# A gather-bound recommendation tower: the waits ahead of a tile's gathers, and one load of all gather indices

## The chip, the cores and the metric

The kernel runs on one core of a Trainium2 chip. The metric is the device time of one execution in microseconds. Three executions of the kernel before took 481.92, 482.22 and 482.24 us, so the median is 482.22 us. A profiled execution of the same kernel took 481.57 us.

## The reference

For each of 2048 samples, 26 embedding rows of 128 floats are fetched by index and put behind the sample's own 128-float row, which makes 27 vectors. The dot products of all 351 pairs of them are formed, the sample's own row is appended, and three dense layers follow.

```
e = stack([tbl_f[ids[:, f]] for f in range(26)], axis=1)      # tables of 1000 to 125000 rows
all_emb = concatenate([bottom_output[:, None, :], e], axis=1)  # 2048 x 27 x 128
gram = einsum('bfd,bgd->bfg', all_emb, all_emb)
z = gram[:, TRIU_I, TRIU_J]                                    # 351 pairs
h = concatenate([z, bottom_output], axis=1)                    # 479 columns
h = maximum(h @ W_top1 + b_top1, 0)                            # 512
h = maximum(h @ W_top2 + b_top2, 0)                            # 256
y = h @ W_top3                                                 # 1
```

## The kernel before

The 2048 samples are 16 tiles of 128, two tiles (`t` = 0 and 1) to a block, eight blocks (`b` = 0 to 7).

**Rows by gather.** For 18 of the 26 tables (19 in the last three blocks) GpSimd fetches a tile's rows with one indirect DMA per table into `rows[t]` (L320): the 128 indices stand in one column of `idx[t]`, one per partition. After each gather it writes a `spacer` tile with a memset (L324), which keeps the gathers apart. GpSimd does nothing else until the last pair loads. That makes 294 gathers: ten tiles of 18 and six of 19.

**Rows by one-hot.** The other 8 (7) tables have 1000 rows each. They are loaded whole (`raw`, eight loads, L270), split by ScalarE and VectorE into a high and a low part (L525, L583), and kept. For each block VectorE casts the indices to fp16 (L553, in block 0 L599 and L604), compares them with row numbers to make one-hot matrices (L565), and TensorE multiplies (L364).

**Transposes, pair products, dense layers.** TensorE transposes the gathered rows in six groups to a tile (L350; each group counts `group_done` up by one, as the one-hot groups do, 16 to a block), ScalarE copies them out of PSUM into `feat[t]` (L469, L480), and TensorE then forms the products of all pairs in two units of 16 sample columns (L378; each unit counts `unit_done`). The products read `feat[t]` and not `rows[t]`. VectorE copies them (L576), SP stores them to `scratch` in DRAM and loads them back in another order as `pairs`, and TensorE runs the dense layers a block behind (L393, L407, L418, L424). The order of TensorE's steps is the list `STEPS`; in block 0 it is `FIRST_STEPS`, where the two product units of tile 0 stand after all groups of tile 0 and around the first group of tile 1.

**One buffer per `t`.** `rows[0]` and `rows[1]` are reused by each block. Before the gathers of a tile, GpSimd therefore waits three times (L310 to L313): for the tile's indices to have landed in `idx[t]`, for `group_done` to reach the last transposes of the block before from this buffer (`ROWS_END`: 10 for tile 0, 16 for tile 1), and for `unit_done` to reach the second product unit of that same earlier tile. It then counts up `tile_open`, for which nobody waits.

**SP's queue.** `load_tile` (L235) waits for the same count of `group_done` and then issues two DMAs, the tile's indices (9.5 KB, 76 bytes to a partition) and its 128 samples' own rows (64 KB). SP runs it in order with the stores and loads of pairs and of the one-hot indices. At the start the order is: `load_tile(0, 0)`, the constants, the first one-hot indices, two raw tables, `load_tile(0, 1)`, the other six raw tables, the weights, one-hot indices of block 1, `load_tile(1, 0)`.

The functions that the change touches, with their line numbers:

Of the kernel before, what the change touches and what calls it, by code (L numbers as in the profile page):

```python
# [19 lines left out]
I32 = mybir.dt.int32  # L20
# [3 lines left out]
P = 128  # L24
# [5 lines left out]
TILES = BATCH // P  # L30
TB = 2
# [6 lines left out]
UNITS = Q // UQ  # L38
# [19 lines left out]
TABLE_AT = [f for f in range(NTAB) if f not in PICKED] + PICKED  # L58
X0 = NF - X
FIRST_PICK = [X0, X0 + 1]  # L60
R = max(FIRST_PICK)
# [68 lines left out]
def wait(eng, sem, value):  # L130

    if isinstance(value, int) and value <= 0:
        return
    eng.wait_ge(sem, value)


def tower(nc, bottom, idx_rows, idx_cols, tables, w1p, w1b, b1, w2, b2, w3, consts, out):
    with ExitStack() as ctx:
        def sb(name, shape, dt=F32):
            return ctx.enter_context(nc.sbuf_tensor(name, shape, dt))  # L140

        def sem(name):
            return ctx.enter_context(nc.semaphore(name))
# [11 lines left out]
        raw = sb("raw", [VP, 2, VC, D])  # L155


        idx = [sb(f"idx{t}", [P, R - 1], I32) for t in range(TB)]
        rows = [sb(f"rows{t}", [P, R, D]) for t in range(TB)]
        feat = [sb(f"feat{t}", [P, Q, S, FP]) for t in range(TB)]  # L160

# [24 lines left out]
        part_hi = sem("part_hi")  # L186
        part_lo = sem("part_lo")
        pad_zero = sem("pad_zero")
        idx_in = [sem(f"idx_in{t}") for t in range(TB)]
        bottom_in = [sem(f"bottom_in{t}") for t in range(TB)]  # L190
        ids_in = sem("ids_in")
        gathered = [[sem(f"gathered{t}_{k}") for k in range(NR)] for t in range(TB)]
        tile_open = sem("tile_open")
        spaced = sem("spaced")
        group_done = sem("group_done")
        group_out = sem("group_out")
# [4 lines left out]
        unit_done = sem("unit_done")  # L201
# [13 lines left out]
        def pair_rows_of(scratch_of, c, s):  # L215

            flat = scratch_of[s * FP:(s + 1) * FP, :, :].rearrange("f g q -> (f g) q")
            at = FC * c * (GW + 1) + 1
            return flat[at:at + FC * (GW + 1), :].rearrange("(f g) n -> f g n", g=GW + 1)[:, 0:K, :]

        def load_last_pairs(eng, loads, loaded):

            eng.wait_ge(gram_stored, 2 * 16 * RUNS)
            for c, s in loads:
                eng.dma_start(pairs_last[TB - 1][:, c, s, :], pair_rows_of(scratch_last[TB - 1], c, s))\
                   .then_inc(loaded[c], 16)

        @block.sync
        def _(sp):
            def load_ids(b):  # L230

                wait(sp, ids_fp16, b)
                sp.dma_start(ids32[:, :], idx_cols[b].to_broadcast((P, X * NB))).then_inc(ids_in, 16)

            def load_tile(b, t):  # L235

                T = TB * b + t
                wait(sp, group_done, GROUPS * (b - 1) + ROWS_END[t])
                sp.dma_start(idx[t][:, :], idx_rows[T]).then_inc(idx_in[t], 16)
                sp.dma_start(rows[t][:, 0, :], bottom[T]).then_inc(bottom_in[t], 16)  # L240

            def store_gram(units, gram_of, scratch_of):

                sp.wait_ge(unit_out, units)
                sp.dma_start(scratch_of[:, 0:NF, :], gram_of).then_inc(gram_stored, 16)
                sp.dma_start(scratch_of[:, NF:GW, :], gram_of[:, 0:K, :]).then_inc(gram_stored, 16)

            def load_pairs(run, pairs_of, scratch_of, bottoms, loaded):

                sp.wait_ge(gram_stored, 2 * 16 * (run + 1))  # L250
                wait(sp, bot_done, bottoms)
                for c in range(NC):
                    for s in range(S):
                        sp.dma_start(pairs_of(c, s), pair_rows_of(scratch_of, c, s)).then_inc(loaded[c], 16)

            def store_block(b):
                store_gram(TB * UNITS * (b + 1), gram[:, :, :], scratch[b])

            def load_block(b):

                load_pairs(b, lambda c, s: pairs[:, c, s, :], scratch[b], b + 1, pairs_in)

            def store_y(blocks, samples, runs):
                sp.wait_ge(mlp_out, MLP * runs)
                sp.dma_start(out[:, blocks, samples], y[:, blocks, samples]).then_inc(y_stored, 16)

            def load_raw(n):

                wait(sp, part_lo, n - 1)
                sp.dma_start(raw[:, n % 2, :, :], tables[PICKED[n]].rearrange("(c p) d -> p c d", p=VP))\  # L270
                    .then_inc(raw_in[n % 2], 16)

            load_tile(0, 0)
            sp.dma_start(const[:, :], consts).then_inc(const_in, 16)
            for cols, loaded in zip(FIRST_IDS, (first_ids_in, ids_in)):
                sp.dma_start(ids32[:, cols], idx_cols[0][:, cols].to_broadcast((P, cols.stop - cols.start)))\  # L276
                  .then_inc(loaded, 16)
            load_raw(0)
            load_raw(1)
            load_tile(0, 1)  # L280
            for n in range(2, X):
                load_raw(n)
            for dst, src in ((w1p_sb, w1p), (w1b_sb, w1b), (w2_sb, w2), (w3_sb, w3), (b1_sb, b1), (b2_sb, b2)):
                sp.dma_start(dst[:], src).then_inc(weights_in, 16)
            load_ids(1)
            load_tile(1, 0)
            with sp.Fori(1, BLOCKS - 1) as i:
                load_tile(i, 1)
                store_block(i - 1)
                load_ids(i + 1)  # L290
                load_block(i - 1)
                load_tile(i + 1, 0)
            load_tile(BLOCKS - 1, 1)
            store_block(BLOCKS - 2)
            load_block(BLOCKS - 2)
            for t in range(TB):
                store_gram(TB * UNITS * (BLOCKS - 1) + UNITS * (t + 1), gram_last[:, t, :, :], scratch_last[t])
                if t == 0:
                    load_pairs(BLOCKS - 1, lambda c, s: pairs_last[0][:, c, s, :], scratch_last[0], 0,
                               last_pairs_in[0])  # L300
            load_last_pairs(sp, SP_LOADS, last_pairs_in[1])
            store_y(slice(0, BLOCKS - 1), slice(0, NB), BLOCKS - 1)
            store_y(slice(BLOCKS - 1, BLOCKS), slice(0, P), BLOCKS)
            store_y(slice(BLOCKS - 1, BLOCKS), slice(P, NB), RUNS)
            sp.wait_ge(y_stored, 16 * 3)

        @block.gpsimd
        def _(pool):
            def gather_tile(b, late, t):
                pool.wait_ge(idx_in[t], 16 * (b + 1))  # L310
                wait(pool, group_done, GROUPS * (b - 1) + ROWS_END[t])

                wait(pool, unit_done, UNITS * (TB * (b - 1) + t + 1))  # L313
                pool.sem_inc(tile_open, 1)
                before = TB * (LOADS[1] * (b - LATE) + LOADS[0] * LATE if late else LOADS[0] * b) + LOADS[late] * t
                for k, group in enumerate(ROWS[late]):
                    for j in group:
                        if j == 0:
                            continue
                        pool.indirect_dma_start(  # L320
                            rows[t][:, j, :], None, tables[TABLE_AT[j - 1]],
                            bass.IndirectOffsetOnAxis(ap=idx[t][:, j - 1:j], axis=0)).then_inc(gathered[t][k], 16)
                        wait(pool, spaced, before + j - 1)
                        pool.memset(spacer[:, :], 0.0).then_inc(spaced, 1)  # L324

            def gather_block(b, late):
                for t in range(TB):
                    gather_tile(b, late, t)

            for b in range(BLOCKS):  # L330
                gather_block(b, int(b >= LATE))

            load_last_pairs(pool, POOL_LOADS, last_pairs_pool)
# [316 lines left out]
```

## Time and profile before

| what | value |
|---|---|
| median of 3 runs | 482.22 us (481.92 to 482.24) |
| profiled execution | 481.57 us |
| its span | 479.8 us |
| outside the span | 1.8 us |
| instructions | 13935 |
| moved by DMA | 48.39 MB, mean 101 GB/s |
| TensorE granted clock, mean | 0.875 |

The span runs from the first instruction of the program to the end of the last; the profiled time is 1.8 us more. "Busy" is the time in which an engine executes something other than waits, branches and DMA issues. In lists of groups, the figure behind the bar is the idle time of the engine just before such instructions, with what ended it; "issue" stands for idle time that no recorded event explains.

### The profile page before, as it was taken

The numbers are of one execution on the slowest core, as the hardware profiler recorded it, in microseconds if no ns is written. First come the engines' busy times: TensorE is split into PE (matmuls) and PEld (weight loads), VectorE is DVE, ScalarE is ACT, GpSimd is POOL, SyncE is SP. The second block draws the span as 40 slices with busy tenths as digits, with TensorE's granted clock in tenths as the row PEclk, the third lists the DMA queues.
The fourth block names the chain that finished last, engine by engine and source line by source line (L and its number), as shares of the span: only waits on it lengthen the run. The fifth ranks groups of instructions, "written<-read, shape, count | busy, mean of one in ns | idle before, by whom it ended". The sixth has DMA issues, their size and how long they took to land.

```text
span 479.8 us, 13935 instructions
## 1 busy us (share of the span) xinstructions
PE 344.9 (72%) x5850; PEld 300.9 (63%) x5850; DVE 180.4 (38%) x307; ACT 152.3 (32%) x248; POOL 400.8 (84%) x596
## 2 busy tenths in 40 slices
PE   0654759777879668695869578697679757877577
PEld 0554649765678547684668558675468645756476
DVE  5476176336161804336160804236060621501010
ACT  1233442324234232324234232233323322423312
POOL 6999868888888988888888988888888888888720
PEclk9978697899789979899799878798798978979869
DMA  5444816321272126311272125421273112513210
GB/s 164 141 133 140 275 39 210 107 53 42 79 233 62 38 53 218 99 49 39 78 230 68 38 53 184 133 56 40 56 243 73 44 43 62 171 49 105 56 66 8
DMA packets 40210, 48.39 MB, mean 101 GB/s; under 512 B 21429, under 2 KB 31899, under 8 KB 39281
## 3 DMA queue, kind: packets, MB, share of 16 engines
q1 hardware_dynamic: 30640, 28.59, 18.4%
q0 software_dynamic: 9536, 19.35, 15.3%
q8 instruction: 23, 0.38, 0.3%
q14 instruction: 11, 0.08, 0.0%
HBM read 37.41 MB, written 10.49 MB: 100 GB/s over the span
## 4 chain that ended last, share of the span: by engine, by line
POOL 72%; issue 10%; DMA 9%; PE 5%; ACT 2%; DVE 1%; SPq 1%; POOLq 0%
POOL rows L320 52%; POOL spacer L324 20%; DMA raw<-tbl 9%; PE gram_ps L378 1%; PE mlp_ps L407 1%; DVE parts L583 1%; ACT parts L525 1%; PE mlp_ps L418 1%; PE turn_ps L364 1%; PE mlp_ps L393 1%; DMA rows<-tbl,idx 1%; PE turn_ps L350 0%; ACT h L498 0%; ACT feat L480 0%; SPq L276 0%
## 5 line engine op out<-in xcount | busy, mean ns | idle before, releaser
L320 POOL DMA_INDIRECT rows<-tbl,idx x294 | 289.6, 985 | 55.0 <-issue 49.1
L364 PE MATMUL turn_ps<-onehot,parts 125*128 125x256 f32 x976 | 138.4, 305 | 17.2 <-DVE parts L583 17.2
L364 PEld LDWEIGHTS turn_ps<-onehot,parts 125*128 125x128 f32 x976 | 131.6, 213 | 19.7 <-issue 11.2
L565 DVE TENSOR_SCALAR onehot<-ids,const 125x512 fp32r<-125x512 f16 (+1 forms) x256 | 131.7, 587 | 28.4 <-PE turn_ps L364 27.4
L350 PE MATMUL turn_ps<-const,rows 128*128 128x128 f32 x310 | 56.7, 305 | 101.0 <-DMA rows<-tbl,idx 96.9
L469 ACT ACTIVATE feat<-turn_ps 128x512 f32<-128x512 f32 (+2 forms) x96 | 84.5, 905 | 117.1 <-PE turn_ps L350 117.1
L576 DVE COPY gram<-gram_ps 128x432 f32<-128x432 f32 x32 | 29.3, 919 | 228.3 <-PE gram_ps L378 228.3
L324 POOL MEMSET spacer<- 128x256 f32 x294 | 109.3, 372 | 0.1
L350 PEld LDWEIGHTS turn_ps<-const,rows 128*128 128x128 f32 x310 | 37.8, 152 | 113.4 <-issue 85.1
L378 PEld LDWEIGHTS gram_ps<-feat 128*32 128x32 f32 x4096 | 49.7, 121 | 21.8 <-issue 17.5
L378 PE MATMUL gram_ps<-feat 128*32 128x27 f32 x4096 | 56.0, 206 | 9.8 <-issue 5.4
L480 ACT ACTIVATE feat<-turn_ps 128x256 f32<-128x256 f32 (+1 forms) x64 | 32.9, 616 | 85.6 <-PE turn_ps L364 85.6
L407 PE MATMUL mlp_ps<-pairs,w1p_sb 117*128 117x256 f32 x168 | 38.2, 383 | 1.5 <-issue 1.5
L418 PE MATMUL mlp_ps<-h,w_sb 128*128 128x256 f32 (+1 forms) x144 | 36.4, 415 | 0.5 <-ACT h L498 0.5
L407 PEld LDWEIGHTS mlp_ps<-pairs,w1p_sb 117*128 117x128 f32 x168 | 31.3, 190 | 5.9 <-issue 1.7
L418 PEld LDWEIGHTS mlp_ps<-h,w_sb 128*128 128x128 f32 x144 | 29.7, 228 | 5.4 <-ACT h L498 0.9
L498 ACT ACTIVATE h<-mlp_ps,b_sb 128x256 f32<-128x256 f32 (+1 forms) x36 | 14.0, 448 | 53.0 <-PE mlp_ps L407 52.8
L525 ACT ACTIVATE parts<-raw 125x1024 fp32r<-125x1024 f32 x8 | 8.5, 1057 | 38.2 <-DMA raw<-tbl 38.2
L393 PE MATMUL mlp_ps<-botT,w1b_sb 128*128 128x256 f32 (+1 forms) x72 | 18.0, 402 | 0.4 <-ACT raw L508 0.4
L583 DVE TENSOR_TENSOR parts<-raw,parts 125x1024 fp32r<-125x1024 f32 x8 | 9.8, 1224 | 19.5 <-ACT parts L525 19.5
L393 PEld LDWEIGHTS mlp_ps<-botT,w1b_sb 128*128 128x128 f32 x72 | 14.1, 223 | 2.2 <-issue 0.7
L501 ACT ACTIVATE h<-mlp_ps,b_sb 128x256 f32<-128x256 f32 (+1 forms) x18 | 8.1, 450 | 22.2 <-PE mlp_ps L418 22.2
(17 smaller groups left out, 54.7 us busy)
## 6 DMA issues: line engine op xcount, KB each, us to landing
ids<-idx_cols SPq DMA_DIRECT2D x7, 1024.0 KB
scratch<-gram SPq DMA_DIRECT2D x7, 864.0 KB, 3.8
rows<-tbl,idx POOLq DMA_INDIRECT x294, 2.5
raw<-tbl SPq DMA_DIRECT2D x8, 500.0 KB
scratch<-gram SPq DMA_DIRECT2D x7, 416.0 KB, 4.9
pairs<-scratch SPq DMA_DIRECT2D x84, 29.2 KB
rows<-bottom SPq DMA_DIRECT2D x16, 64.0 KB
scratch_last<-gram SPq DMA_DIRECT2D x2, 432.0 KB, 2.6
```

Source lines behind the costliest of these rows:

```text
L320: pool.indirect_dma_start(rows[t][:, j, :], None, tables[TABLE_AT[j - 1]], bass.IndirectOffsetOnAxis(ap=idx[t][:, j - 1:j], axis=0)).then_ ...
L324: pool.memset(spacer[:, :], 0.0).then_inc(spaced, 1)
L350: last = pe.transpose(turn_ps[:, n % RING, a, :], rows[t][:, j, :], ident)
L364: last = pe.matmul(turn_ps[:, n % RING, 2 * a:2 * a + 2, :], parts[:, x, m, c, :], onehot[g % HOT][:, c, a * NB:(a + 1) * NB], start=(c == ...
L378: last = pe.matmul(gram_ps[s * FP:(s + 1) * FP, u % 2, r * NF:(r + 1) * NF], feat[t][:, u * UQ + r, s, :], feat[t][:, u * UQ + r, s, 0:NF] ...
L393: pe.matmul(mlp_ps[:, j // 2, j % 2, 0:n], w1b_sb[:, j * P:(j + 1) * P], bot, start=(j % 2 == 0), stop=False, skip_group_check=True)
L407: last = pe.matmul(mlp_ps[:, j // 2, j % 2, 0:n], w1p_sb[:, c, j * P:(j + 1) * P], chunk.rearrange("p s q -> p (s q)"), start=False, stop= ...
L418: last = pe.matmul(mlp_ps[:, j, 0, 0:n], w2_sb[:, c, j * P:(j + 1) * P], h1[:, c, 0:n], start=(c == 0), stop=(c == 3))
L469: act.activation(feat[t][:, :, :, group.start:group.stop].rearrange("d q s f -> d f s q"), turn_ps[:, n % RING, 0:len(group), :].rearrange ...
L480: last = act.activation(feat[t][:, :, :, group.start:group.stop].rearrange("d q s f -> d f s q"), bank[:, t, :, :].rearrange("d f (s q) -> ...
L565: last = dve.tensor_scalar(onehot[g % HOT][:, c, 0:len(group) * NB], ids16[0:VP, (group.start - X0) * NB:(group.stop - X0) * NB], const[0: ...
L576: dve.tensor_copy(gram_of[:, :, u * UQ:(u + 1) * UQ].rearrange("p g q -> p q g"), gram_ps[:, u % 2, 0:UQ * NF].rearrange("p (q g) -> p q g ...
```

## The change

All tiles' indices now stand in one tile `idx` of 128 x 16 x 19 int32 (1216 bytes to a partition, 155.6 KB in all). They are loaded by one DMA, the first that SP issues, and GpSimd waits for it once, ahead of its first gather. The 16 index loads in `load_tile` are gone, and so are GpSimd's wait for them, its wait for `unit_done` and the count of `tile_open`. Ahead of a tile's gathers only the wait for `group_done` is left. The array `idx_rows` in DRAM is laid out by partition so that the load is contiguous in each.

```diff
-        idx = [sb(f"idx{t}", [P, R - 1], I32) for t in range(TB)]
+        idx = sb("idx", [P, TILES, R - 1], I32)
@@
-        idx_in = [sem(f"idx_in{t}") for t in range(TB)]
+        idx_in = sem("idx_in")
@@
-        tile_open = sem("tile_open")
@@ load_tile
                 wait(sp, group_done, GROUPS * (b - 1) + ROWS_END[t])
-                sp.dma_start(idx[t][:, :], idx_rows[T]).then_inc(idx_in[t], 16)
                 sp.dma_start(rows[t][:, 0, :], bottom[T]).then_inc(bottom_in[t], 16)
@@ start of SP's program
+            sp.dma_start(idx[:, :, :], idx_rows).then_inc(idx_in, 16)
             load_tile(0, 0)
@@ gather_tile
-                pool.wait_ge(idx_in[t], 16 * (b + 1))
                 wait(pool, group_done, GROUPS * (b - 1) + ROWS_END[t])
-
-                wait(pool, unit_done, UNITS * (TB * (b - 1) + t + 1))
-                pool.sem_inc(tile_open, 1)
@@
-                            bass.IndirectOffsetOnAxis(ap=idx[t][:, j - 1:j], axis=0)).then_inc(gathered[t][k], 16)
+                            bass.IndirectOffsetOnAxis(ap=idx[:, TB * b + t, j - 1:j], axis=0))\
+                            .then_inc(gathered[t][k], 16)
@@ start of GpSimd's program
+            pool.wait_ge(idx_in, 16)
             for b in range(BLOCKS):
                 gather_block(b, int(b >= LATE))
@@ kernel
-    idx_rows = given("idx_rows", ids[:, TABLE_AT[:R - 1]].reshape(TILES, P, R - 1))
+    idx_rows = given("idx_rows", ids[:, TABLE_AT[:R - 1]].reshape(TILES, P, R - 1).transpose(1, 0, 2))
```

## Rows read from the trace of the kernel before

**Rows 1.** The page: busy time, share and instructions by engine.
```profile
PE 344.9 (72%) x5850; PEld 300.9 (63%) x5850; DVE 180.4 (38%) x307; ACT 152.3 (32%) x248; POOL 400.8 (84%) x596
```
**Rows 2.** The page: the chain that ended last, by engine.
```profile
POOL 72%; issue 10%; DMA 9%; PE 5%; ACT 2%; DVE 1%; SPq 1%; POOLq 0%
```
**Rows 3.** The page: GpSimd's two groups (busy, mean ns | idle before).
```profile
L320 POOL DMA_INDIRECT rows<-tbl,idx x294 | 289.6, 985 | 55.0 <-issue 49.1
L324 POOL MEMSET spacer<- 128x256 f32 x294 | 109.3, 372 | 0.1
```
**Rows 4.** Who waited for whom: us in total, times, longest.
```profile
POOL rows L320 <- issue: 49.1, 292, 1.4
...
POOL rows L320 <- PE turn_ps L350: 3.0, 1, 3.0
POOL rows L320 <- DMA idx<-idx_rows: 2.9, 1, 2.9
```
**Rows 5.** Timeline of GpSimd, 0 to 75 us: start, us, instruction, [idle before].
```profile
3.31 1.15 POOL L320 DMA_INDIRECT rows<-tbl,idx  x1 [2.85 <-DMA idx<-idx_rows]
...
61.81 0.33 POOL L324 MEMSET spacer<- 128x256 f32 x1
65.15 2.02 POOL L320 DMA_INDIRECT rows<-tbl,idx  x1 [3.01 <-PE turn_ps L350]
...
69.46 0.95 POOL L320 DMA_INDIRECT rows<-tbl,idx  x1 [0.16 <-issue]
```
**Rows 6.** Timeline of all engines around that idle stretch.
```profile
57.21 0.49 PE L350 MATMUL turn_ps<-const,rows 128*128 128x128 f32 x3
...
57.73 0.33 SPq L239 DMA_DIRECT2D idx<-idx_rows  x1
...
63.52 0.72 PE L378 MATMUL gram_ps<-feat 128*32 128x27 f32 x61 [1.38 <-issue]
...
64.29 0.92 DVE L576 COPY gram<-gram_ps 128x432 f32<-128x432 f32 x1 [2.15 <-PE gram_ps L378]
65.05 1.22 DVE L553 CAST ids<-ids 128x2048 f16<-128x2048 int32 x1
```
**Rows 7.** DMA issues of the run: KB each, median us to landing.
```profile
idx<-idx_rows SPq DMA_DIRECT2D x16, 9.5 KB
ids<-idx_cols SPq DMA_DIRECT2D x1, 256.0 KB, 3.8
...
const<-consts SPq DMA_DIRECT2D x1, 68.0 KB, 1.9
```
**Rows 8.** Stretches: length, busy PE, PEld, DVE, ACT, POOL; clock, DMA share, GB/s.
```profile
0.00:10.00 10.00, 0.00 (x0) 0.00 (x0) 5.15 (x10) 1.28 (x1) 6.22 (x13) 1.00 0.58 168
...
65.00:95.00 30.00, 22.78 (x390) 21.36 (x389) 19.64 (x36) 10.89 (x17) 26.90 (x38) 0.83 0.43 134
```
**Rows 9.** TensorE's waits between 66 and 95 us.
```profile
PE turn_ps L350 <- DMA rows<-tbl,idx: 4.9, 2, 3.2
```
**Rows 10.** The gathers' line: ns min/median/max, first and last start.
```profile
L320 POOL DMA_INDIRECT rows<-tbl,idx x294: 949/951/2022, 3.3 to 452.3; - x147
```
**Rows 11.** Timelines of VectorE and GpSimd where a cast meets a gather.
```profile
105.49 1.20 DVE L553 CAST ids<-ids 128x2048 f16<-128x2048 int32 x1
...
105.42 1.39 POOL L320 DMA_INDIRECT rows<-tbl,idx  x1 [0.17 <-issue]
```
**Rows 12.** Timeline, start of the run: subtractions of VectorE beside gathers.
```profile
13.96 1.23 DVE L583 TENSOR_TENSOR parts<-raw,parts 125x1024 fp32r<-125x1024 f32 x1 [2.98 <-ACT parts L525]
14.27 1.74 POOL L320 DMA_INDIRECT rows<-tbl,idx  x1 [0.17 <-issue]
...
19.39 0.95 POOL L320 DMA_INDIRECT rows<-tbl,idx  x1 [0.17 <-issue]
19.41 1.23 DVE L583 TENSOR_TENSOR parts<-raw,parts 125x1024 fp32r<-125x1024 f32 x1 [4.23 <-ACT parts L525]
```
**Rows 13.** Timeline of GpSimd, the last two tiles.
```profile
426.34 0.95 POOL L320 DMA_INDIRECT rows<-tbl,idx  x1 [1.39 <-issue]
...
452.30 0.95 POOL L320 DMA_INDIRECT rows<-tbl,idx  x1 [0.17 <-issue]
```
**Rows 14.** Timeline of TensorE: the last transpose of the run.
```profile
454.92 0.45 PE L350 MATMUL turn_ps<-const,rows 128*128 128x128 f32 x1 [0.57 <-DMA rows<-tbl,idx]
```

## The prediction

> **What bounds the kernel now.** I read the page first. GpSimd is the busiest engine, 84% of the span [rows 1], but a share alone decides nothing, so the chain that ended last comes next: 72% of the span on it is GpSimd's work and a further 10% is "issue" [rows 2]. GpSimd runs two kinds of instruction, 294 gathers (289.6 us) and 294 memsets (109.3 us), with 55.0 us of idle time before gathers, of which 49.1 us is "issue" [rows 3]. The view of waits shows that this "issue" is 292 small gaps, none over 1.4 us, and that GpSimd truly waited only twice: 2.9 us for its first indices and 3.0 us once, which the view puts down to a transpose on TensorE [rows 4]. So GpSimd runs as a chain of gather, memset, small gap from its first gather at 3.31 us [rows 5] to its last at 452.30 us [rows 13], and whatever its start, its two waits and its instruction lengths add or lose, the end moves by. The rest, 27.5 us from the last gather's start to the end of the span (479.8 - 452.3), follows it: the last transpose still waited 0.57 us for a gather to land [rows 14]. TensorE has room: between 65 and 95 us, right after the long wait, it is busy 22.78 of 30 us [rows 8] and waits 4.9 us for gathers in nearly the same stretch [rows 9].
>
> **The long wait, and which of the three waits it is.** The memset before it ends at 61.81 + 0.33 = 62.14 us and the next gather, the first of tile 0 of block 1, starts at 65.15 us [rows 5]. Three waits stand ahead of it in the code. Which of them ended last decides the case, for one of them is kept. The kept one is `group_done`: the last transposes of tile 0 end at 57.21 + 0.49 = 57.70 us, and SP, whose `load_tile` waits for the same count, issues its load at 57.73 us [rows 6]. So the kept wait was over 4.4 us before GpSimd got there. The index load issued at 57.73 us has no landing of its own in the view; that of a 68 KB load is 1.9 us and that of 256 KB 3.8 us [rows 7], which would put it between 59.6 and 61.5 us, also before 62.14. The third is `unit_done`: the second product unit of tile 0 ends at 63.52 + 0.72 = 64.24 us, and VectorE, which waits for that same unit, starts its copy at 64.29 us [rows 6]. The gather follows 0.86 us behind that. The name in the view, a transpose of L350, belongs to the neighbouring transposes that TensorE started at the same moment; I take `unit_done` as what held GpSimd.
>
> **The change, part by part.**
>
> First, the wait for `unit_done` goes. Without a wait the gap between a memset and the next gather is 0.16 or 0.17 us, as at 69.46 us [rows 5]. The first gather of block 1 then starts 3.01 - 0.17 = 2.84 us earlier relative to what is before it. At the 14 later tiles GpSimd never waits (one such wait in the whole run, [rows 4]), so there the removed wait is worth nothing. What is late next: the kept `group_done` has 4.4 us in hand here, and a later tile's buffer was transposed a whole tile of gathers (18 times about 1.5 us) before it is wanted again. Gain: 2.84 us. Bounds: 0 if the kept wait is the true one, 3.01 at most.
>
> Second, the index load at the start. Only this one is exposed, since the first gather waits for it. The load grows from 9.5 KB to 155.6 KB, so 146 KB more must land. The trace has no load of this size at an empty queue. Bound from below: nothing, if the load is spread so thin that its fixed time rules. Bound from above: at the mean rate of the first 10 us, 168 GB/s [rows 8], 146 KB take 0.87 us. Between them, from 68 KB in 1.9 us to 256 KB in 3.8 us [rows 7] is 188 KB in 1.9 us, about 99 GB/s, which would make 1.5 us, but the second of these was queued behind the first and others, so I treat 1.5 us as the far end. The load is alone at its issue, so the faster rows are nearer; half of 0.87 us, 0.4 us, is my value. Everything of GpSimd shifts by it.
>
> The Trainium skill, "DMA: Bandwidth & Descriptors", section "Anatomy of one DMA", gives a fixed part of some 2 us and 436 GB/s beyond it, fitted for DMAs issued by GpSimd. An estimate from that page is 146 KB / 436 GB/s = 0.33 us more, which speaks against the change by that much; the sum below would then end 0.07 us lower. The 1.9 us that 68 KB took here agrees with its fixed part.
>
> Third, fifteen index loads leave SP's queue and three sequencer steps leave each tile of GpSimd. The steps are hidden: in the later tiles the gap before a first gather is the usual one, as rows 4 says by its count of waits. SP's loads lie beside GpSimd's work; each is 0.33 us of SP's time [rows 6], and SP waits most of the time for transposes. Value 0, bounds 0 on both sides as long as GpSimd is the chain. The samples' own rows come to TensorE sooner, if anything; in the first microseconds they come behind the larger index load, but the first transposes wait for gathers too.
>
> Fourth, the first gathers of block 1 meet VectorE differently. Gathers are 951 ns in the middle, and up to 2022 ns [rows 10]. The longest is the very one behind the wait: it starts 0.10 us into the 1.22 us cast of VectorE [rows 5, 6] and ends at 67.17 us, 0.90 us after the cast does, as if it had begun its work only then. A cast that starts 0.07 us after its gather costs less, 1.39 - 0.95 = 0.44 us [rows 11]. In the changed kernel gathers start at about 62.31 + 0.4 = 62.7, then 64.15 and 65.6 us (a period of 1.44 us: 0.95 + 0.33 + 0.16). The cast stays where TensorE's products put it, at 65.05 us plus up to 0.4 us, so the third gather starts some 0.2 to 0.55 us inside it and loses 0.65 to 1.0 us instead of 1.07 us. Value: 0.2 us gained; bounds 1.07 gained, if it meets none, and 0 gained.
>
> The Trainium skill, "SBUF — State Buffer", section "Who interferes with whom", says that of a two-port cast and a GpSimd instruction the one that starts first holds the shared port pair and the other is blocked for the whole of it. The row of the blocked gather agrees (2.02 us), while the gather at 105.42 us, which started first, still took 1.39 us. By the rule strictly, a third gather that comes first would lose nothing, and the sum would end 0.9 us lower.
>
> Fifth, the same meetings in the first 57 us are shuffled. VectorE subtracts eight times there (1.23 us each). A gather that starts inside such a subtraction is stretched, 1.74 us instead of 0.95, and one that starts 0.02 us ahead of it is not [rows 12]. If the index load delays GpSimd and the raw tables alike, nothing changes; if not, each of the eight can win or lose up to 0.8 us. As chance hits I put this at 0, plus or minus 0.8 us.
>
> **The sum.** -2.84 + 0.4 + 0 - 0.2 + 0 = -2.64 us. Made on the profiled execution: 481.57 - 2.64 = 478.93 us, span 479.8 - 2.6 = 477.2 us. The median of the runs shown is 0.65 us above the profiled one, so the time is 482.22 - 2.64 = 479.6 us, 0.55% less.
>
> **Rivals.**
>
> A small gain: the index load lands near its far end (1.1 to 1.5 us) or the subtractions of the first blocks turn out dearer by 0.8 us or so. Then the gain is about 1.3 us and the time 480.9 us. For it: the first 10 us are crowded, with raw tables and gathers at a DMA share of 0.58 [rows 8]. Against it: the load is first in its queue.
>
> A large gain: a single 1.39 us "issue" gap on GpSimd near the end, 1.22 us over the usual [rows 13], depends on how many instructions went before and disappears, or the cast and the subtractions miss the gathers. Time 482.22 - 2.64 - 1.2 = 478.4 us. For it: nothing in the trace releases this gap. [...]
>
> The change doesn't take the wait away: the name in the view, the transpose of L350, is right, and GpSimd is held by a count that stays. Then only the index load is left, 482.22 + 0.4 = 482.6 us, no change. Against it stands the load of SP at 57.73 us on the same count.
>
> Slower: the index columns now stand 1216 bytes apart from partition to partition instead of 76, in a tile with one dimension more, and each gather reads its indices dearer. There are 294 gathers on the chain, so this decides from 2.64 us / 294 = 9 ns each; at 20 ns it costs 5.9 us and the time is 485.5 us. For it: gathers are the bound and all of them change. Against it: a gather that meets nothing takes 949 to 951 ns [rows 10] whichever of the 19 columns and two tiles it reads, so the address seems not to count.
>
> **How the numbers follow.** Forecast 0.64, with its own range of 478.9 to 480.4 us; small gain 0.14; large gain 0.12; wait not taken away 0.06; dearer gathers 0.04. What a measurement of this kernel can tell is about 0.2%, 0.96 us, so from 481.3 to 483.2 us is no change. A fifth of the small gain's chance (0.03) falls there, with the 0.06 of the kept wait. Faster 0.64 + 0.11 + 0.12 = 0.87, same 0.09, slower 0.04. The range takes in most of the small and the large gain: 478.3 to 481.1 us.
>
> **What would show it.** In the profile after: no idle time over 0.2 us on GpSimd between 60 and 70 us, where the 3.01 us were; the first gather between 3.5 and 4.2 us; the last gather's start near 449.7 us; one gather near 65.6 us stretched to about 1.6 to 1.9 us; the median of gathers still 951 ns; the last transpose again waiting for a gather. The prediction is wrong if a wait of some 3 us is still there before the first gather of block 1, if another appears at a later tile, or if the tail behind the last gather grows beyond 27.5 us.

## The result and the profile after

The changed kernel takes 477.07 us (median of 11 runs, 474.64 to 479.88); the kernel before, timed beside it, 482.22 us (median of 11, 479.62 to 485.3). The ratio is 0.9895 (95% interval 0.9866 to 0.9924), so about 5.1 us less. Forecast were 479.6 us and a range of 478.3 to 481.1 us: the sign is right, and the gain came out about twice the 2.64 us of the sum. The three close runs of before on which the prediction leaned (481.92 to 482.24) were luck: single executions of one kernel lie up to 5.7 us apart. A later series of the same changed kernel (below) had 0.9857 (0.9831 to 0.9883).

The profiled execution took 476.52 us, with a span of 474.7 us (before 481.57 and 479.8). From the page, the busy times by engine, the chain that ended last by engine, and the two groups of GpSimd:

```profile
PE 344.1 (72%) x5850; PEld 301.8 (64%) x5850; DVE 180.9 (38%) x307; ACT 152.4 (32%) x248; POOL 401.3 (85%) x596
...
POOL 83%; issue 11%; PE 3%; DMA 1%; ACT 1%
...
L315 POOL DMA_INDIRECT rows<-tbl,idx x294 | 290.2, 987 | 50.9 <-issue 48.1
...
L320 POOL MEMSET spacer<- 128x256 f32 x294 | 109.1, 371 | 0.2
```

GpSimd is as busy as before to 0.5 us [rows 1, 3]; only idle time ahead of gathers has gone, 55.0 to 50.9 us. The row to read longest is the chain. Before, it had 72% GpSimd, 9% DMA and 5% TensorE [rows 2]; now it has 83% GpSimd and 1% DMA. The chain of before ran through the loads of the raw tables and TensorE up to the start of block 1 and only then on GpSimd. It now runs on GpSimd from the first gather on. The page of the kernel before names the lines of its chain, with the raw tables third:

```profile
POOL rows L320 52%; POOL spacer L324 20%; DMA raw<-tbl 9%; PE gram_ps L378 1%; PE mlp_ps L407 1%; DVE parts L583 1%; ACT parts L525 1%; PE mlp_ps L418 1%; PE turn_ps L364 1%; PE mlp_ps L393 1%; DMA rows<-tbl,idx 1%; PE turn_ps L350 0%; ACT h L498 0%; ACT feat L480 0%; SPq L276 0%
```

The timeline of GpSimd after, at the start, around the first gather of block 1 (62.16 us), at the first gather of the last tile and at the last gather of the run:

```profile
3.32 1.15 POOL L315 DMA_INDIRECT rows<-tbl,idx  x1 [2.87 <-DMA idx<-idx_rows]
...
62.16 0.95 POOL L315 DMA_INDIRECT rows<-tbl,idx  x1 [0.16 <-issue]
...
65.04 1.84 POOL L315 DMA_INDIRECT rows<-tbl,idx  x1 [0.17 <-issue]
...
422.85 0.95 POOL L315 DMA_INDIRECT rows<-tbl,idx  x1 [0.17 <-issue]
...
448.80 0.95 POOL L315 DMA_INDIRECT rows<-tbl,idx  x1 [0.17 <-issue]
```

Set against [rows 5] and [rows 13] these divide the 5.06 us between the two spans:

- the first gather starts at 3.32 us instead of 3.31: the larger index load costs 0.01 us;
- block 1 starts at 62.16 us instead of 65.15: 2.99 us gained;
- the last tile starts at 422.85 us instead of 426.34: 3.49 us gained by now. The 1.39 us gap there is now 0.17 us, which gives 1.22 us, and 0.72 us was lost in between: the seven gathers that meet a cast are stretched by 4.5 us in all instead of 3.7;
- from the last gather's start to the end it takes 25.92 us instead of 27.49: 1.57 us more.

The last item is TensorE's clock. Stretches of the kernel before and then of the changed one, over the same 23 matmuls of the first dense layer for the last tile but one (columns as in [rows 8]; the clock is the figure after POOL's):

```profile
463.00:467.40 4.40, 4.35 (x23) 4.16 (x22) 0.00 (x0) 0.41 (x2) 2.55 (x4) 0.61 0.32 106
```
```profile
459.50:462.30 2.80, 2.69 (x23) 2.53 (x22) 0.00 (x0) 0.37 (x2) 1.20 (x2) 1.00 0.30 115
```

The same work took 4.35 us at a granted clock of 0.61 in the one execution and 2.69 us at 1.00 in the other. A clock of 1.00 is the upper of the two levels, 2.4 GHz; 0.61 is the mean of a stretch that lies for the most part at the lower one, 1.2 GHz. In the 3 us just ahead TensorE had 1.00 in both executions and was busy for 0.86 us before and 0.69 us after, so these rows don't tell why only the one fell. So three questions are left for experiments. Is the wait worth 2.8 to 3 us, or more? Is the late gap of 1.39 us a matter of the program or of chance? And the 1.57 us of the tail?

### The profile page after: what moved, and what is told of

The parts are those of the page before. It is cut to its first block, busy times and chain, and to the rows that moved or that the text cites. A ratio compares the mean times of both kernels' runs of the same rounds, so it can differ in the third digit from the quotient of the medians.

```text
span 474.7 us, 13866 instructions
## 1 busy us (share of the span) xinstructions
PE 344.1 (72%) x5850; PEld 301.8 (64%) x5850; DVE 180.9 (38%) x307; ACT 152.4 (32%) x248; POOL 401.3 (85%) x596
## 4 chain that ended last, share of the span: by engine, by line
POOL 83%; issue 11%; PE 3%; DMA 1%; ACT 1%
POOL rows L315 61%; POOL spacer L320 23%; PE mlp_ps L404 1%; PE mlp_ps L415 1%; PE gram_ps L375 1%; PE mlp_ps L390 1%; DMA rows<-tbl,idx 1%; DMA idx<-idx_rows 0%; ACT h L495 0%; PE turn_ps L347 0%; ACT feat L466 0%; PE mlp_ps L421 0%; ACT h L498 0%; ACT raw L505 0%
## 5 line engine op out<-in xcount | busy, mean ns | idle before, releaser
L315 POOL DMA_INDIRECT rows<-tbl,idx x294 | 290.2, 987 | 50.9 <-issue 48.1
L415 PE MATMUL mlp_ps<-h,w_sb 128*128 128x256 f32 (+1 forms) x144 | 39.2, 439 | 0.5 <-ACT h L495 0.5
L415 PEld LDWEIGHTS mlp_ps<-h,w_sb 128*128 128x128 f32 x144 | 31.7, 241 | 6.3 <-ACT h L495 0.9
```

Of the source, the lines that this page charges most:

```text
L315: pool.indirect_dma_start(rows[t][:, j, :], None, tables[TABLE_AT[j - 1]], bass.IndirectOffsetOnAxis(ap=idx[:, TB * b + t, j - 1:j], axis=0))\
L415: last = pe.matmul(mlp_ps[:, j, 0, 0:n], w2_sb[:, c, j * P:(j + 1) * P], h1[:, c, 0:n], start=(c == 0), stop=(c == 3))
```

## Experiments

**The kernel before once more, and one part of the change at a time.** The first of these is the kernel before without an edit.

> The kernel before, unchanged, timed and profiled once more. Theory A (the wait of 3 us is the fixed part of the gain, and 1.22 us of late idle time on GpSimd and 1.6 us of a slow TensorE clock in the tail were chance of one profiled execution): ratio 1.000, the 3.0 us wait is there at the first gather of block 1, and the late 1.39 us gap and the slow tail come or not by chance; times of single executions are spread over some 4 us. Theory B (the late gap belongs to the program of before, at its place): the gap of 1.39 us stands again before the first gather of the last tile.

Measured: 0.9998 (0.9979 to 1.0016). The row of its timeline at the start of block 1:

```profile
65.83 2.03 POOL L320 DMA_INDIRECT rows<-tbl,idx  x1 [5.52 <-PE turn_ps L350]
```

The same kernel waits 5.52 us here, not 3.01. GpSimd got there at 60.31 us instead of 62.14, since fewer gathers of block 0 were stretched (five over 1.15 us after the first, against eight), and block 1 began later, at 65.83 us. That answers theory A halfway: the wait is longer than the 3.0 us it named. The late gap stood again, 1.39 us at the same tile, as theory B has it.

Next, the wait alone is taken out of the kernel before (the excerpts show the lines that matter; the line that makes the semaphore `tile_open` comes and goes with its count):

```diff
-                wait(pool, unit_done, UNITS * (TB * (b - 1) + t + 1))
```

> The kernel before with GpSimd's wait for unit_done taken out alone; indices are still loaded tile by tile. If the removed wait is the whole of the fixed gain: first gather of block 1 starts near 62.3 us, time 2.8 to 3.5 us below before (ratio 0.993 to 0.994). If the 16 index loads or the steps that went with them bring the rest of the 5.1 us: ratio 0.993 or more, with 2 us missing against the full change. If the kept group_done was the true wait: the 3 us gap stays, ratio 1.000.

Measured: 0.9932 (0.9909 to 0.9955), 3.3 us less. Block 1 starts at 61.86 us with no idle time ahead of it. So it was `unit_done` and not the kept `group_done`. The late gap is still there (1.32 us), and the two series of the full change are faster than this by a further 1.8 and 3.6 us.

The index loads alone, with the waits for `group_done` and `unit_done` and the count kept, i.e. the changed kernel with these lines put back:

```diff
+                wait(pool, unit_done, UNITS * (TB * (b - 1) + t + 1))
+                pool.sem_inc(tile_open, 1)
```

> The kernel before with all indices loaded once ahead, while GpSimd still waits for unit_done at each tile and counts tile_open. If the index loads are worth nothing: the 3 us gap at the first gather of block 1 is there, first gather near 3.3 us, ratio 1.000. If the fifteen loads taken from SP and from GpSimd's program are worth the 2 us that the removed wait does not explain: ratio 0.995 to 0.996.

Measured: 1.0005 (0.9982 to 1.0028). The wait is 4.87 us (block 1 starts at 67.41 us), the late gap 1.32 us. One load instead of sixteen is worth nothing that these runs can tell. Its first gather started at 3.89 us; over the profiles with the large load, but for one in which sixteen counts stand ahead of it, it is 3.24 to 3.93 us (3.44 on average over eight) against 2.69 to 3.40 us (3.24 over five) with the small one, so the exposed cost of the load is about 0.2 us on average, which is less than either group is spread.

The wait put back at one place, in the changed kernel:

```diff
                 wait(pool, group_done, GROUPS * (b - 1) + ROWS_END[t])
+                if (b, t) == (1, 0):
+                    wait(pool, unit_done, UNITS)
```

> The changed kernel with the wait for unit_done put back at one place only, the first tile of block 1. If that single stall is the gain: all of 3 us is back, ratio to before 0.996 to 1.000, and GpSimd's idle row shows one wait of about 3 us. If the fourteen other waits cost something each (steps at each tile), the time stays near the changed kernel, ratio 0.990.

Measured: 0.9951 (0.9931 to 0.997), 2.4 us less than before. The wait is back in full:

```profile
65.33 1.38 POOL L317 DMA_INDIRECT rows<-tbl,idx  x1 [5.79 <-PE turn_ps L349]
```

So block 1 starts at 65.33 us, as before the change, and yet more than 1 us of gain is left. It can't lie at this wait. What this kernel lacks is the late gap: the last tile's first gather comes 0.17 us behind its memset.

**The changed kernel again, and the late gap.**

> The changed kernel, unchanged, once more. Its first gather of block 1 starts near 62 us where the kernels with the wait start it between 65.2 and 67.4 us (mean of four 65.9), so 3.9 us come from the wait on average, not 2.84; the late gap of 1.3 us before the last tile is absent as in its first profile. Sum 5.1 us, ratio 0.989 to 0.990. If both were chance of one execution, the gap is back and the ratio is 0.993.

Measured: 475.46 us, ratio 0.9857 (0.9831 to 0.9883), a little beyond the forecast. Block 1 starts at 60.41 us, and the late gap is absent. The row is the start of block 1:

```profile
60.41 0.95 POOL L315 DMA_INDIRECT rows<-tbl,idx  x1 [0.17 <-issue]
```

Then the count that nobody reads is put back alone:

```diff
                 wait(pool, group_done, GROUPS * (b - 1) + ROWS_END[t])
+                pool.sem_inc(tile_open, 1)
```

> The changed kernel with the count of tile_open put back and no wait. The gap of 1.3 us before the last tile stood in all four kernels with this count and in neither without. Theory C (the count, or the sequencer step it takes, makes the gap): the gap is back, ratio about 0.992 to 0.993. Theory D (the gap hangs on something else in the program, its length or its waits): no gap, ratio as the changed kernel, 0.989 to 0.990.

Measured: 0.9914 (0.989 to 0.9938). The gap is back (1.30 us before the gather at 423.60 us); block 1 starts at 61.58 us. Theory C's half. The other half is the kernel before with that same count taken out:

> The kernel before with the count of tile_open taken out alone; all three waits stay. Theory C: the late gap goes and with it 1.2 us, ratio 0.997 to 0.998, while the wait of 3 to 5.5 us at block 1 stays. Theory D: the gap stays, ratio 1.000.

Measured: 0.9984 (0.9961 to 1.0007), and the gap stays, 1.29 us. Theory C falls: it is not the count as such. Its waits alone also leave a step of their own in the trace ahead of each tile from block 1 on, while the single wait of the changed kernel is part of the gather. Two kernels told apart whether such a step counts at the tile or in the length of the program. One has a single count, at the last tile:

```diff
+                if (b, t) == (BLOCKS - 1, 1):
+                    pool.sem_inc(tile_open, 1)
```

> The changed kernel with one count of tile_open put back, at the last tile alone. If the late gap is made by the steps that stand at the head of that tile: gap of 1.3 us before the first gather of the last tile, ratio about 0.990. If it comes of the number of steps in GpSimd's whole program (572 or more recorded ahead of that gather in the five kernels with the gap, 559 or fewer in the four without): no gap with one step more, ratio as the changed kernel, 0.986 to 0.989.

Measured: 0.9914 (0.9881 to 0.9947), and the gap is there with one step more in the whole program:

```profile
424.07 0.95 POOL L318 DMA_INDIRECT rows<-tbl,idx  x1 [1.30 <-issue]
```

The other has all sixteen counts ahead of the first gather:

```diff
             pool.wait_ge(idx_in, 16)
+            for _ in range(TILES):
+                pool.sem_inc(tile_open, 1)
```

> The changed kernel with all sixteen counts of tile_open put ahead of the first gather of the run, none at a tile. If the number of steps in the whole program makes the late gap: it is back, 1.3 us, though no tile has a step more. If the steps at the last tile's head make it: no gap.

Measured: 0.9895 (0.9851 to 0.9938). No gap at the last tile, although the program is as long as that of the kernel with a count at each. The first gather of the run came later instead, at 5.11 us: the trace has the sixteen counts 0.08 us apart ahead of it. Its idle time is the longest in this row:

```profile
POOL rows L316 <- issue: 52.5, 293, 4.7
```

The gap comes with a step of GpSimd's sequencer (the part of the engine that waits, counts and issues) that stands by itself at the head of the last tile. The idle time is 1.29 to 1.39 us instead of the usual 0.17, so removing it is worth 1.1 to 1.2 us. Across all fourteen profiles it is there in each of the eight with such a step (two of before, six of other kernels) and in none of the six without.

How the step brings the gap about isn't shown. It isn't the step's own time: in the chain of the kernel with one late count, the count (L312) takes 0.02 us and stands one gather earlier than the gap:

```profile
421.38 0.02 POOLq L312
...
422.78 1.30 issue
424.07 0.95 POOL rows L318
```

The trace also records the loads of program code as packets of their own, and none of them starts in the gap in any of the eight profiles; the nearest to this one start at 413.53 and 427.62 us.

**What held block 1.** Two kernels shorten the memsets of block 0 from 256 to 32 columns, so that GpSimd is through it sooner, once in the kernel before and once in the changed one:

```diff
-                        pool.memset(spacer[:, :], 0.0).then_inc(spaced, 1)
+                        pool.memset(spacer[:, 0:SPACE if b else 32], 0.0).then_inc(spaced, 1)
```

> The kernel before with the memsets of block 0 cut from 256 to 32 columns, so that GpSimd is through block 0 some 5 to 10 us sooner. If the start of block 1 hangs on unit_done and not on GpSimd: the wait before it grows by the same 5 to 10 us, the start stays at 65.2 to 67.4 us, ratio 1.000. If GpSimd's own time in block 0 counted (the 3.01 us of the first profile being the whole slack): start earlier by 3 us at most of what it saves, ratio below 0.997.

Measured: 0.9987 (0.9963 to 1.0011). GpSimd is done with block 0 at 54.82 us and then waits 8.75 us:

```profile
54.68 0.14 POOL L324 MEMSET spacer<- 128x32 f32 x1
63.57 2.02 POOL L320 DMA_INDIRECT rows<-tbl,idx  x1 [8.75 <-PE turn_ps L350]
```

GpSimd was there 4.7 to 7.7 us earlier than in the five other profiles with this wait, and block 1 began only 1.6 us ahead of the first of them, with no measurable change in time. GpSimd's own work in block 0 doesn't decide the end while the wait for `unit_done` stands. The start came 1.6 us under the range forecast; the profile of this one execution doesn't say why.

> The same cut of the memsets of block 0 in the changed kernel. Without unit_done the next limit of block 1 is group_done, reached near 57.7 us in the kernel before. Expected: GpSimd arrives near 52 to 56 us, waits there for a transpose, starts block 1 near 58 to 59 us, 3 us ahead of the changed kernel (60.4 to 62.2 us), ratio 0.980 to 0.983. If the gathers without their spacing get slower by as much as the memsets get shorter: no change against the changed kernel.

Measured: 474.3 us, 0.9818 (0.9765 to 0.987). Timeline of all engines where block 1 starts:

```profile
55.79 0.49 PE L347 MATMUL turn_ps<-const,rows 128*128 128x128 f32 x3
...
56.31 0.33 SPq L238 DMA_DIRECT2D rows<-bottom  x1
56.55 0.95 POOL L315 DMA_INDIRECT rows<-tbl,idx  x1 [1.80 <-PE turn_ps L347]
```

With the wait gone, the same edit moves block 1: it starts 5.0 us ahead of the mean without the edit (61.53 us, below). GpSimd is held by `group_done`, the kept wait, for 1.80 us: the last transposes of tile 0 end at 56.28 us, SP is released at 56.31, and the gather starts at 56.55. The page of this kernel has DMA back on the chain, at 11%. The raw tables and the work behind them hold block 1 again, but it starts some 9 us sooner than with the wait (65.80 us on average, below).

**The casts.** In the changed kernel the cast of the one-hot indices was moved to ScalarE, behind its copies for the step `dense` 1 of the block before (for block 1, to the end of block 0). The excerpt leaves out the waits and calls that move with it. It was to test the price the prediction gave to a cast meeting a gather.

```diff
-                dve.tensor_copy(ids16[:, :], ids32[:, :]).then_inc(ids_fp16, 1)
+                act.activation(ids16[:, :], ids32[:, :], ACT.Copy).then_inc(ids_fp16, 1)
```

> The changed kernel with the seven casts of one-hot indices done by ScalarE instead of VectorE. If a cast on VectorE stretches the gather that it meets (0.44 to 1.07 us each, seven times): seven stretched gathers of 1.38 us and more go from 65 us on, 3.5 to 4.5 us less than the changed kernel, ratio to before 0.981 to 0.984. If ScalarE's longer turn (2 us or so a block) delays TensorE until gathers are held, or it is the meeting that matters and VectorE's next instruction takes its place: ratio as the changed kernel, 0.989 to 0.990.

Measured: 473.0 us, 0.9813 (0.9775 to 0.9852). The two groups to read are GpSimd's gathers, with their busy time, and then the one-hot comparisons of VectorE with what ended their waits:

```profile
L315 POOL DMA_INDIRECT rows<-tbl,idx x294 | 283.5, 964 | 50.9 <-issue 47.9 <-DMA idx<-idx_rows 2.8 <-PE turn_ps L347 0.2
...
L565 DVE TENSOR_SCALAR onehot<-ids,const 125x512 fp32r<-125x512 f16 (+1 forms) x256 | 131.7, 587 | 70.0 <-ACT ids L524 41.3 <-PE turn_ps L361 21.3 <-PE turn_ps L347 7.3
```

Gathers take 283.5 us instead of 290.2, and from 65 us on only one is over 1.15 us (1.19), where the changed kernel has seven of 1.38 us and more. About 4.5 us of the 6.7 lie at these seven; the rest lies in block 0, where the edit changes nothing, and is chance. From the first gather of block 1 to the last of the run it takes 382.80 us, against 386.64 and 387.58 us in the two profiles of the changed kernel. VectorE waits 41.3 us for ScalarE's casts, but no gap of GpSimd after the first gather is over 0.2 us. The medians of this kernel and of the one with the fast start are the lowest of all. The changed kernel had 475.46 us in the same series as this one and was not run in the series of the fast start. With its interval in that series (0.9831 to 0.9883) both intervals overlap, so what each edit gains over the changed kernel is read from the profiles. The two were not run together.

## Why the prediction missed

**What bounds the kernel.** Half right. After the start of block 1 everything hangs on GpSimd, in both kernels. Ahead of it, the prediction let GpSimd's chain begin at the first gather. But the page said 9% DMA and 5% TensorE on the chain [rows 2], and the prediction passed over both. They were the raw tables, the one-hot products and the pair products of block 0. Block 1's start was set by them, and GpSimd's wait was only what was left between the two. Fast starts (0.9987 with the wait, 0.9818 without it) show this.

**Which wait it was.** Right: `unit_done`, as the kernel with that wait alone removed shows. The load of SP at 57.73 us [rows 6] was the row that told it, against the name in the list of waits.

**First term, -2.84 us: mis-sized.** It was the working that failed: a leftover between two independent chains was read from one execution. In five profiles with this wait and the full memsets the waits were 3.01, 5.52, 4.87, 5.79 and 5.67 us, and block 1 started at 65.15, 65.83, 67.41, 65.33 and 65.30 us, 65.80 on average. In five without it, it started at 62.16, 60.41, 61.86, 61.58 and 61.66 us, 61.53 on average (59.68 us with the casts on ScalarE and 62.35 us with sixteen counts ahead are left out, as these kernels differ in more). The difference is 4.3 us. The first profile had the shortest wait of all. The bound "3.01 at most" held for that execution alone. The fifth term, chance meetings in block 0 at plus or minus 0.8 us, belongs to this one: the five starts without the wait span 1.75 us, while with the wait such hits only changed how long GpSimd waited.

**Second term, +0.4 us: small miss.** It was 0.01 us between the first two profiles and about 0.2 us over all, less than the spread. The estimate from the Trainium skill, "DMA: Bandwidth & Descriptors", section "Anatomy of one DMA", was 0.33 us, which is nearer than 0.4 but above what the profiles show too.

**Third term, 0 for the sequencer's steps: wrong.** The prediction argued that the gap ahead of a tile's first gather is the usual one. That holds for thirteen of the fifteen tiles after the first; block 1's first has the wait, and the last tile's gap is 1.39 us [rows 13]. The prediction knew this row and put it among the rivals as a matter of how many instructions went before. The gap comes with the separate step at that tile's head, and removing that step was part of the change, worth 1.1 to 1.2 us. What decided it was the pair of kernels with one count at the tile (gap) and sixteen counts ahead (no gap).

**Fourth term, -0.2 us: right in the first pair by luck.** The third gather after the start, at 65.04 us, took 1.84 us, against 2.02 us for the stretched one before, 0.18 us less. But the prediction had it start inside the cast, and it started 0.41 us ahead of it. Over the five profiles with the wait the gather at this cast took 2.02, 2.03, 1.38, 1.38 and 1.38 us; over the five without it four took 1.83 to 1.85 us, and in the fifth the memset behind the gather took 1.30 us instead of 0.33. So on average the change loses about 0.2 us here, and in the first pair it lost 0.7 us over all seven casts. That casts stretch gathers is shown by the kernel without them. The Trainium skill, "SBUF — State Buffer", section "Who interferes with whom", says that whichever of the two issues first gets the shared pair for the whole instruction, and the prediction took from it that a gather which comes first would lose nothing. Here the gather at 65.04 us started ahead of the cast, which came at 65.45 us and ran 1.32 us, and it was stretched all the same, as was the one at 105.42 us in the profile before. The measurements decide against taking a gather as safe because it came first.

**The tail, taken as fixed.** It was 27.49 us in the first profile of before and 25.92 us after. Over the fourteen profiles it runs from 25.47 to 29.24 us. With the wait in place (six profiles) it is 27.49, 27.98, 26.59, 29.24, 25.47 and 26.66 us, without it (eight) 25.92, 25.66, 25.50, 25.47, 26.58, 26.51, 26.62 and 29.23 us. The averages differ by 0.8 us, the spreads are wider than that. Whether the change has a share in the tail stays open; most of the 1.57 us of the first pair was the clock of one execution.

**The new sum.** 4.3 us at the start of block 1, in which the 0.2 us of the index load and the stretched gathers of block 0 are contained, and 1.2 us of late gap, less 0.2 us at the first cast, make 5.3 us. The two series of the full change show 5.1 us (0.9895) and 6.9 us (0.9857).

**Rivals.** The small gain, the kept wait and the dearer gathers are out: the median gather is 950 ns (before 951) with indices 1216 bytes apart. "A large gain" named the right row; its reason, the number of instructions ahead, is what the sixteen counts ahead of the first gather speak against.

## What to carry to other kernels

A wait on the bounding engine is the difference between two chains, and where these vary it must be read from several executions, or both chains' ends must be followed. If the chain of waits shows work of other engines, the busy engine wasn't the bound in that stretch, and the start after the wait, not the wait's length, is the number to compare. Before pricing a removed step at nothing, look at the gap at each place where it stood, the odd one above all. Where casts on VectorE stretch the bounding gathers, try them on ScalarE: here that took 3.8 us or more off the time from block 1's first gather to the last of the run, although a cast takes 1.91 us there instead of 1.2.

## What the runs showed of the hardware

- A gather on GpSimd (0.95 us alone) that meets a cast of VectorE (1.2 us alone) takes 1.38 to 2.09 us, whether it starts up to 0.55 us ahead of the cast or up to 0.44 us inside it. Two that started 0.60 and 0.69 us ahead kept their 0.95 us, and the memset behind them took 1.30 us. With the seven casts on ScalarE, none of the gathers from 65 us on took over 1.19 us.
- A memset of 128x32 takes 0.14 us and one of 128x256 0.33 us, at times 0.5. With the short ones between them, seven or eight gathers of block 0 took 1.19 to 1.34 us, which with the long ones none to two do; most kept their 0.95 us.
- A count of a semaphore or a separate wait at the head of the last tile comes with 1.3 us of idle time on GpSimd instead of 0.17. At the other tiles it adds nothing that the profile shows; sixteen counts in a row ahead of the first gather stand 0.08 us apart. Why that tile alone is open.
- Single executions of one program on one core spread over up to 5.7 us of 480. Sources seen in profiles are stretched gathers at the start and stretches of TensorE at the lower clock in the tail.
